# Two quantised attentions rewritten so that the score rows are keys, with the softmax divided by way of a logarithm

### What is the reference?

```python
def _fq(x, delta, zp, n_bits):
    xi = _round_ste(x / delta) + zp
    xq = jnp.clip(xi, 0.0, 2.0 ** n_bits - 1.0)
    return (xq - zp) * delta

def _attn(x, ctx, wq, wk, wv, wo, bo, dq, dk, dv, dw):
    q = (x @ wq).reshape(b, n, H, DH).transpose(0, 2, 1, 3)
    k = (ctx @ wk).reshape(b, m, H, DH).transpose(0, 2, 1, 3)
    v = (ctx @ wv).reshape(b, m, H, DH).transpose(0, 2, 1, 3)
    sim = jnp.einsum('bhid,bhjd->bhij', _fq(q, dq, 128.0, 8), _fq(k, dk, 128.0, 8)) * SCALE
    attn = jax.nn.softmax(sim, axis=-1)
    out = jnp.einsum('bhij,bhjd->bhid', _fq(attn, dw, 0.0, 8), _fq(v, dv, 128.0, 8))
    return out.transpose(0, 2, 1, 3).reshape(b, n, D) @ wo + bo

x = _attn(h1, h1, a1_wq, a1_wk, a1_wv, a1_wo, a1_bo, d_q1, d_k1, d_v1, d_w1) + x
x = _attn(h2, context, a2_wq, a2_wk, a2_wv, a2_wo, a2_bo, d_q2, d_k2, d_v2, d_w2) + x
```

### What does the change do?

Both attentions now go through a new function with the scheme of the float attentions, extended to the quantised softmax. A step t of its fully unrolled loop works on several samples at once. For each sample TensorE makes the scores three times: once with queries on partitions, for the maximum, and twice with keys on partitions. The first of these two takes away the maximum; ScalarE's exponential of it goes to TensorE, which sums it over the keys by a multiplication with constants. ScalarE takes the logarithm of the sums, and GpSimd adds it in five small operations to the maximum, split into bf16 parts. The second pass takes away both, so that ScalarE's second exponential is the quotient already. GpSimd rounds it, for all heads, and TensorE multiplies it with the values. The projections are made for four samples at once and rounded by VectorE; the keys' heads are spread over a zeroed tile by DMA, and in cross0 the values too. VectorE's sums, reciprocals and clips of the probabilities, ScalarE's divisions and TensorE's turning of the probabilities are gone. Constants of 449 more columns are loaded, and two context tiles are allocated after self0.

```diff
-class Attn:
-def run_steps(eng, units, ring, before, after, step):
-class At:
-def attention(nc, T, c):
...
+def quant_attention(nc, T, c):
+
+    M, own = c.M, c.ctx is None
+    NG, KR, HPG = 4, 32, 4
+    COLS = HPG * M
+    chunks = (0, N, 2 * N, 3 * N) if own else CHUNKS
+    NCH = len(chunks)
+    RT = N if own else ROWS_T
+    VW = 640 if own else NCH * D
+    SLOTS, PARTS = 3, 5
...
+    T0, T1 = -11, B + 6
...
+        S = ps("S", [128, 2, BANK])
+        ST = [ps(f"T{i}", [128, 2, BANK]) for i in range(2)]
+        P = ps("P", [128, BANK])
+        O = ps("O", [128, BANK])
+        d_out, t_out, y_out = O[:, 0:N], O[:, N:2 * N], O[:, 3 * N:3 * N + D]
+        m_out = O[:, 2 * N:2 * N + 64].bitcast(BF16)
+
...
+        def scores(b, u):
+            for g in range(2):
+                j = 2 * u + g
+                last = nc.tensor.matmul(S[:, g, 0:COLS].rearrange("p (i m) -> p i m", i=HPG), q_of(b, j),
+                                        k_rows(b, j), start=True, stop=True)
+            last.then_inc(*s_S.up())
+
+        def turned_scores(b, u, sel, n, done):
+            for ch in range(NCH):
+                for g in range(2):
+                    j = 2 * u + g
+                    nc.tensor.matmul(ST[u][0:RT, g, ch * N:(ch + 1) * N], k_chunk(b, j, ch), q_of(b, j),
+                                     start=(ch == 0), stop=False, skip_group_check=True)
+            for ch in range(NCH):
+                for g in range(2):
+                    j = 2 * u + g
+                    last = nc.tensor.matmul(ST[u][0:RT, g, ch * N:(ch + 1) * N], sel[KR * j:KR * j + KR, ch, :],
+                                            mT[KR * j:KR * j + KR, n % 2, :], start=False, stop=(ch == NCH - 1),
+                                            skip_group_check=True)
+            last.then_inc(*done.up())
+
+        @block.tensor
...
+            for t in range(T0, T1):
+                if inside(t):
+                    wait_turned_free(t, 1, True)
+                    turned_scores(t, 1, sel1, t, s_R1)
+                b = t - 1
+                if inside(b):
+                    pe.wait_ge(*s_dT.at(b + 1))
+                    nc.tensor.transpose(t_out, dT[:, :], T['ident']).then_inc(*s_DT.up())
...
+                if inside(t + 2):
+                    pe.wait_ge(*s_mx.at(2 * (t + 2) + 1))
+                    scores(t + 2, 1)
+                if inside(t - 3):
+                    wait_turned_free(t, 0, False)
+                    pe.wait_ge(*s_mT.at(t + 1))
+                    turned_scores(t - 3, 0, sel2, t, s_R2)
...
+                if inside(t - 3):
+                    wait_turned_free(t, 1, False)
+                    turned_scores(t - 3, 1, sel2, t, s_R2)
+                if inside(t):
+                    pe.wait_ge(*s_e1.at(2 * t + 2))
+                    if t > 0:
+                        pe.wait_ge(*s_lg.at(t))
+                    pe.wait_ge(*s_mT.at(t + 2))
...
+                    for ch in range(NCH):
+                        for j in range(NG):
+                            last = nc.tensor.matmul(d_out[KR * j:KR * j + KR, :], d_chunk(ch), E[0:RT, j, ch, :],
+                                                    start=(ch == 0), stop=(ch == NCH - 1), skip_group_check=True)
+                    last.then_inc(*s_den.up())
...
+                    for j in range(NG):
+                        nc.tensor.matmul(P[KR * j:KR * j + KR, 0:N], vn[0:M, b // 4 % SLOTS, b % 4, j:j + 125:4],
+                                         less[0:M, :], start=True, stop=False, skip_group_check=True)
+                    for ch in range(NCH):
+                        for j in range(NG):
+                            last = nc.tensor.matmul(P[KR * j:KR * j + KR, 0:N], v_chunk(b, j, ch),
+                                                    pr[0:RT, b % 2, j, ch, :], start=False, stop=(ch == NCH - 1),
+                                                    skip_group_check=True)
+                    last.then_inc(*s_pv.up())
+                if inside(t + 1):
+                    pe.wait_ge(*s_mT.at(t + 2))
+                    wait_turned_free(t + 1, 0, True)
+                    turned_scores(t + 1, 0, sel1, t + 1, s_R1)
+
+        @block.scalar
...
+            def probs(b, u):
+                act.wait_ge(*s_R2.at(2 * b + u + 1))
+                if b > 0:
+                    act.wait_ge(*s_pr.at(2 * (b - 1) + u + 1))
+                nc.scalar.activation(p[0:RT, 2 * u:2 * u + 2, :, :].rearrange("p j c q -> p j (c q)"),
+                                     ST[u][0:RT, :, 0:NCH * N], ACT.Exp, scale=scale[0:RT]).then_inc(*s_e2.up())
+
...
+                if inside(t):
+                    for u in range(2):
+                        act.wait_ge(*s_R1.at(2 * t + u + 1))
+                        if u == 0 and t > 0:
+                            act.wait_ge(*s_den.at(t))
+                        nc.scalar.activation(E[0:RT, 2 * u:2 * u + 2, :, :].rearrange("p j c q -> p j (c q)"),
+                                             ST[u][0:RT, :, 0:NCH * N], ACT.Exp, scale=scale[0:RT])\
+                            .then_inc(*s_e1.up())
+                b = t - 1
+                if inside(b):
+                    act.wait_ge(*s_DT.at(b + 1))
...
+                    nc.scalar.activation(lg[:, b % 2, :, :], t_out.rearrange("p (j r) -> p j r", j=NG)[:, :, 0:HPG],
+                                         ACT.Ln, scale=dw).then_inc(*s_lg.up())
+                if inside(t - 3):
+                    probs(t - 3, 0)
...
+                for i in range(HPG):
+                    sp.dma_start(kbd[i:125 + i:4, s, i, :], kT[i:125 + i:4, g % 2, :]).then_inc(*s_kbd[s].up(16))
...
+            def round_probs(b, u):
+                pool.wait_ge(*s_e2.at(2 * b + u + 1))
+                if b > 1:
+                    pool.wait_ge(*s_pv.at(b - 1))
+                for j in (2 * u, 2 * u + 1):
+                    last = nc.gpsimd.tensor_scalar(pr[0:RT, b % 2, j, :, :].rearrange("p c q -> p (c q)"),
+                                                   p[0:RT, j, :, :].rearrange("p c q -> p (c q)"),
+                                                   255.0, HALF_ONE, ALU.min, ALU.add)
+                last.then_inc(*s_pr.up())
+
...
+                b = t - 1
+                if inside(b):
+                    n = b + 3
+                    cell = mp[:, n % 2, :, 4:8]
+                    parts = mpb[:, n % 2, :, 8:16].rearrange("p j (i two) -> p j i two", two=2)
+                    mid, high, low = parts[:, :, :, 0], parts[:, :, :, 1], mpb[:, n % 2, :, 16:20]
+                    pool.wait_ge(*s_lg.at(b + 1))
+                    nc.gpsimd.tensor_scalar(la[:, :, :], lg[:, b % 2, :, :], unscale, None,
+                                            ALU.mult).then_inc(*s_L.up())
+                    pool.wait_ge(*s_L.at(PARTS * b + 1))
+                    pool.wait_ge(*s_M.at(n - 1))
+                    nc.gpsimd.tensor_tensor(cell, la[:, :, :], mx[:, b % 6, :, :], ALU.add).then_inc(*s_L.up())
+                    pool.wait_ge(*s_L.at(PARTS * b + 2))
+                    nc.gpsimd.tensor_tensor(lr[:, :, :], cell, high, ALU.subtract).then_inc(*s_L.up())
+                    pool.wait_ge(*s_L.at(PARTS * b + 3))
+                    nc.gpsimd.tensor_copy(mid, lr[:, :, :]).then_inc(*s_L.up())
+                    pool.wait_ge(*s_L.at(PARTS * b + 4))
+                    nc.gpsimd.tensor_tensor(low, lr[:, :, :], mid, ALU.subtract).then_inc(*s_L.up())
+                if inside(t - 3):
+                    round_probs(t - 3, 0)
+
+        @block.vector
...
+            def find_max(b, u):
+                dve.wait_ge(*s_S.at(2 * b + u + 1))
+                nc.vector.tensor_reduce(mx[:, b % 6, 2 * u:2 * u + 2, :], SV, AXX, ALU.max).then_inc(*s_mx.up())
+
...
-        attention(nc, T, Attn("self0", N, 16, 'L0q1', None, 'a1_wq', 'a1_wk', 'a1_wv', 'a1_wo', 'L0_xattn_ln1_',
-                              None, None, 'L0_xattn_a1_bo', True))
+        quant_attention(nc, T, Quant("self0", N, 'L0q1', None, 'a1_wq', 'a1_wk', 'a1_wv', 'a1_wo', 'L0_xattn_ln1_',
+                                     'L0_xattn_a1_bo'))
+        sb('ctxT', [128, FLAT])
+        sb('chT', [128, FLAT])
         norm_stats(nc, T, "norm2")
         prepare_context(nc, T)
-        attention(nc, T, Attn("cross0", MC, 16, 'L0q2', 'ctxT', 'a2_wq', 'a2_wk', 'a2_wv', 'a2_wo',
-                              'L0_xattn_ln2_', None, None, 'L0_xattn_a2_bo', True))
+        quant_attention(nc, T, Quant("cross0", MC, 'L0q2', T['ctxT'], 'a2_wq', 'a2_wk', 'a2_wv', 'a2_wo',
+                                     'L0_xattn_ln2_', 'L0_xattn_a2_bo'))
```

More of the change, by code:

```diff
@@ L14 @@
 HALF_ONE = 1024.0
-E_SCALE = 2048.0
 FLAT = B * MC
@@ L21 @@
 SEL16 = SEL8 + 3 * ROWS_T
+SELL = SEL16 + 2 * MC
+HEAD1 = SELL + 3 * ROWS_T
+HEAD2 = HEAD1 + 4
+DSELF = HEAD2 + 4
+DCROSS = DSELF + 36
 CT = (FLAT + 127) // 128
@@ L1398, in _ @@
             dve.wait_ge(s_w, 16 * (1 + len(FIRST)))
```

(31 more changed lines are left out.)

862 lines of the change are left out of this document (324 added, 538 removed).

### What did one profiled run look like?

How to read it: one execution, slowest core, us unless ns; L and a number is a source line. 1 busy time by engine, 2 the same in 40 slices (tenths; PEclk the granted TensorE clock), 3 DMA queues, 4 the chain that set the end, 5 groups by cost and what they waited for, 6 DMA issues and landing times. The chain is left out here.

```text
span 2200.2 us, 68589 instructions
## 1 busy us (share of the span) xinstructions
PE 1858.5 (84%) x23056; PEld 1330.7 (60%) x23056; DVE 1582.8 (72%) x4551; ACT 1457.6 (66%) x3656; POOL 685.3 (31%) x1447
## 2 busy tenths in 40 slices
PE   1777777777688888878998999799999998999990
PEld 0444444444465666655665777488888675888880
DVE  4999999999699999985544777466665001666658
ACT  1888888888499999973333777466666442666660
POOL 0344444444144544442101222222222221222223
PEclk9999999999699999988997999799999997999995
DMA  5000000000000000000000000000000000000002
GB/s 185 1 1 0 0 0 0 0 0 1 1 2 0 0 0 0 0 1 1 0 0 1 3 3 3 4 11 11 12 12 11 1 0 4 11 12 12 12 10 77
DMA packets 54877, 22.26 MB, mean 10 GB/s; under 512 B 42256, under 2 KB 50512, under 8 KB 54544
## 3 DMA queue, kind: packets, MB, share of 16 engines
q1 hardware_dynamic: 53088, 15.97, 3.2%
q10 hardware_dynamic: 1584, 3.48, 0.5%
HBM read 10.19 MB, written 4.19 MB: 7 GB/s over the span
## 5 line engine op out<-in xcount | busy, mean ns | idle before, releaser
L832 PE MATMUL cross_T<-cross_qT,cross_kbd 32*103 32x128 f32 (+1 forms) x4096 | 320.5, 285 | 0.3
L1047 POOL TENSOR_TENSOR cross_kbd<-cross_kT,consts 128x308 f32<-128x308 f32 (+1 forms) x192 | 117.7, 615 | 580.7 <-PE cross_T L837 574.4
L825 PE MATMUL cross_S<-cross_kbd,cross_qT 32*128 32x308 f32 (+1 forms) x1536 | 277.9, 438 | 6.5 <-DVE cross_mx L1083 5.1
L1105 DVE TENSOR_REDUCE cross_mx<-cross_S 128x8 f32<-128x616 f32 (+1 forms) x192 | 133.0, 692 | 148.1 <-PE cross_S L825 148.1
L832 PEld LDWEIGHTS cross_T<-cross_qT,cross_kbd 32*103 32x103 f32 (+1 forms) x4096 | 236.9, 160 | 1.9 <-ACT cross_mT L960 0.8
L415 ACT ACTIVATE self_pq<-self_ex,self_rq 128x128 f16<-128x128 f32 x768 | 237.1, 394 | 0.6 <-DVE self_rq L662 0.6
L415 ACT ACTIVATE cross_pq<-cross_ex,cross_rq 128x77 f16<-128x77 f32 x768 | 205.2, 353 | 0.8 <-DVE cross_rq L662 0.8
L1083 DVE TENSOR_REDUCE cross_mx<-cross_S 128x8 f32<-128x616 f32 (+1 forms) x192 | 132.3, 689 | 92.1 <-PE cross_S L825 89.6
L825 PEld LDWEIGHTS cross_S<-cross_kbd,cross_qT 32*128 32x128 f32 x1536 | 119.4, 188 | 117.5 <-issue 111.9
L869 PE MATMUL cross_O<-cross_E,cross_vz 103*32 103x128 f32 (+1 forms) x5120 | 183.4, 279 | 2.8 <-DVE cross_o L1119 2.6
L371 ACT ACTIVATE self_ex<-self_S,qc 128x1024 f32<-128x1024 f32 x128 | 142.5, 1113 | 60.6 <-PE self_S L242 54.3
(11 more groups left out here) (199 smaller groups left out, 4973.8 us busy)
## 6 DMA issues: line engine op xcount, KB each, us to landing
out<-fin_y SPq DMA_DIRECT2D x16, 256.0 KB, 2.3
cross_vz<-cross_vf SPq DMA_DIRECT2D x64, 38.5 KB
mats<-in_mats ACTq DMA_DIRECT2D x1, 1216.0 KB, 8.3
cross_vz<-cross_vf SPq DMA_DIRECT2D x32, 26.0 KB
cross_vz<-cross_vf SPq DMA_DIRECT2D x32, 25.5 KB
L_ff_w<-in_L_ff_w ACTq DMA_DIRECT2D x3, 256.0 KB, 14.1
rows<-in_rows ACTq DMA_DIRECT2D x1, 576.0 KB, 12.2
L_ff_w<-in_L_ff_w ACTq DMA_DIRECT2D x1, 512.0 KB, 13.3
```

Of the source, the lines that this page charges most:

```text
L825: last = nc.tensor.matmul(S[:, g, 0:COLS], q_of(b, j), k_of(b, j), start=True, stop=True)
L832: nc.tensor.matmul(ST[u][0:RT, g, t * N:(t + 1) * N], k_of(b, j)[:, c0:c0 + RT], q_of(b, j), start=(t == 0), stop=False, skip_group_check= ...
L1105: nc.vector.tensor_reduce(mx[:, b % 2, 0:2, :], SV, AXX, ALU.max).then_inc(*s_mx.up())
```

### How fast was the old version?

| | |
|---|---|
| time, median of 3 runs | 2200.5 us (2198.17 to 2203.11) |
| the profiled execution's own time | 2202.14 us |
| its span | 2200.2 us |
| TensorE (PE) busy | 1858.5 us, 84% |
| VectorE (DVE) busy | 1582.8 us, 72% |
| ScalarE (ACT) busy | 1457.6 us, 66% |
| GpSimd (POOL) busy | 685.3 us, 31% |
| mean granted TensorE clock | 0.944 |

### What did the forecast say?

The prediction took TensorE to become the limit of both attentions in place of VectorE. From 2200 us it took off 150 for shorter steps and added 15 for fill, drain and set-up: 2065 us, 8 times in 10 between 1965 and 2160.

### Did it help?

The kernel now needs 19.6% more time.

The changed kernel takes 2630.87 us, the median of 4 runs (2629.8 to 2637.97), against 2201.81 us for the kernel before in the same comparison: a ratio of 1.196, with a 95% interval of 1.193 to 1.199. It is slower by some 429 us.

The account below looks back on a forecast made before the run.

Parts of the forecast that it names:

- That VectorE limited the two attentions before, and would be relieved: Self0 and cross0: VectorE, busy 236.06 of 240 and 155.33 of 160 us, would fall to 4.8 and 3.8 us a sample.
- The cost of GpSimd's rounding: Four operations of 512 columns a sample, perhaps 0.65 us each; with log steps and norm, GpSimd about 5 us.
- One rate for all operations: GpSimd's rounding of 512 columns was sized from the 372 ns row for 128 columns, at perhaps 0.65 us each.
- TensorE as the next limit: Both attentions: TensorE becomes the limit, with some 6.2 us of work a sample in self0 and 4.8 in cross0.
- The forecast step of 6.1 us in self0: Time a sample in self0 allowing for imperfect overlap, instead of 7.7 us before; 5.1 us in cross0.
- The sum: Whole kernel: 2200 - 150 + 15 = 2065 us.
- shorter steps: Both attentions: 64 samples, each 1.6 us shorter in self0 and 0.7 in cross0, gain about 150 us.
- a longer fill and drain: Some 15 us lost, together with clearing the spread tiles and more constants.
- The forecast way to a slower kernel: TensorE, in program order, waits for exponentials, logarithms and GpSimd's log chain: 8.4 and 7.0 us a sample, about 2335 us; slower 0.13.

### Why was the prediction wrong?

The main cause: GpSimd's rounding, the smaller of the value and 255 and then the addition of 1024, takes 1931 ns for 512 columns and 1498 ns for 384, four times a sample, and so GpSimd sets the length of every step in both attentions. With this rounding moved to VectorE and nothing else changed, the kernel took 2068.2 us instead of 2630.9; with it left on GpSimd and the minimum replaced by a multiplication by one, 2109.8 us.

- **That VectorE limited the two attentions before, and would be relieved: right.** It was busy 236.1 of 240 us in self0 and 155.3 of 160 us in cross0 before; after, it works 120.6/25.5 = 4.7 us a sample in self0 and 171.1/44.5 = 3.8 us in cross0, against the 4.8 and 3.8 us estimated. ScalarE's 121.5/25.5 = 4.8 us stands against the 4.9 estimated.
- **The cost of GpSimd's rounding: the step that failed.** The prediction put it at "perhaps 0.65 us each", by the 372 ns that GpSimd's rounding of 128 columns took before, and so GpSimd at about 5 us a sample in self0. It measured 1.93 us each, and GpSimd worked 261.95/25.5 = 10.3 us of a step of 11.0 us. The rest of its work was sized well: 262.0 - 196.8 = 65.2 us in 25.5 samples, 2.6 us each, where about 2.4 were left for it. The row it leaned on was of another operation: the kernel before multiplied and added, the change takes a minimum and adds. The scaling by columns was sound: with multiply and add in the same place, 512 columns took 0.70 us.
- **One rate for all operations, taken without a reason: wrong.** On the same 512 columns GpSimd took 620 to 696 ns for multiply then add, 1931 ns for min then add, 1504 ns for add alone and 1494 ns for min alone. The Trainium skill (GPSIMD Engine Reference, section 4.1, Engine selection) says that GpSimd runs one-input elementwise work at roughly line rate, and its section 3.1 (Elementwise — side-by-side cycle accounting) has 769 ns measured for 512 elements as the best case of a tight loop. The runs agree for multiply then add and not for the other three, and the measurement decides.
- **TensorE as the next limit: right for cross0, not shown for self0.** The prediction had 6.2 us of matmuls a sample in self0 and 4.8 in cross0. With the rounding on VectorE, TensorE was busy 99% of cross0 at 200/41.5 = 4.8 us a sample; in self0 it worked 251.3/48 = 5.2 us of steps of 5.8, about a microsecond less than estimated, and VectorE, with the rounding added, was at 97%. With multiply and add on GpSimd, TensorE was at 89% and GpSimd at 88% of self0. The forecast step of 6.1 us in self0, taken for imperfect overlap, was also shorter than the 6.2 us of TensorE's own work in it.
- **The sum: errors that cancelled.** The kernel with the rounding on VectorE took 2068 us, beside the predicted 2065, but that is luck. The prediction had 150 us gained by shorter steps and 15 lost by a longer fill and drain. From first to last output of a sample, self0 took 360 us instead of 475 and cross0 302 instead of 366, about 179 us gained; the first output of self0 came 20 us later, and 18 us more lay between the two attentions, about 39 us lost. The difference is the 140 us between the two profiled executions. The kernel with multiply and add on GpSimd, where a rounding of 512 columns cost 0.70 us, close to the 0.65 assumed, took 2109.8 us, 45 more than predicted.
- **The forecast way to a slower kernel: wrong mechanism.** It had TensorE, which works in program order, waiting for exponentials, logarithms and GpSimd's small operations behind the logarithm, with 2335 us. Order and operations are the same in the kernel that took 2068 us with only the rounding moved. TensorE did wait, but for the rounding: its matmuls 55.9 us in a stretch of 300.
- **TensorE's clock: low in the slow kernel, but not what made it slow.** The granted clock averaged 0.65 in self0 and 0.53 in cross0, the second near the lower of its levels of 1.2 and 2.4 GHz; in self0 TensorE waited 55.9/28 = 2 us of each step for the rounding. GpSimd was busy 94 and 92% of these stretches and the profile shows it waiting for no other engine, so a faster TensorE could hardly have shortened the steps. With the rounding on VectorE the clock was 0.97 and 0.98. By the busy shares it had a price of its own once GpSimd's rounding was fast: with multiply and add there, cross0 ran at a clock of 0.82 with TensorE busy 96%, and took 342 us from first to last output instead of the 302 at 0.98. That is most of the 42 us between these two kernels; the prediction had no term for it, and the reason for this clock stays open.

### What carries over to other kernels?

Before an elementwise pass is given to GpSimd, look for a row with the same operations, not only the same engine and types: multiply then add took 0.70 us where min then add took 1.93 us on the same 512 columns. An engine that was idle most of the time becomes the limit if its step is longer than that of the engine relieved, so every receiving engine needs a sum of its own with rows that match. Where a clip has to go with the rounding, VectorE did both in 446 ns.

### What did the runs show of the hardware that was not expected?

GpSimd's rate for an elementwise operation with one or two scalars fell into two classes here, f32 in and fp16 out. Fast were multiply then add (620 ns for 512 columns with constants, 695 with a column), min then max (509 ns for 384) and add then multiply (587 ns for 384). Slow were min then add (1931 ns for 512, 1498 for 384), add then min (1516 ns for 384), multiply then min (1569 ns for 384), and min or add alone (1494 and 1504 ns for 512). An estimate from the two shapes, if 103 or 128 partitions make no difference: min then add costs (1931 - 1498)/128 = 3.4 ns for each further column, multiply then add (696 - 589)/128 = 0.8 ns. The norm's subtract then multiply, f32 in and out, moved to GpSimd by the change, seems slow as well: 806 ns for 128 columns, against 291 ns on VectorE before. The 256 slow roundings of self0 took 1919 to 1962 ns each, so nothing that the other engines did beside them made much difference. Why these pairs are fast, and others not, stays open; no run looked into it.
